# x folded into the first out-projection additions, a first step by rounded halves, and new turns of the out projection

## The chip, the cores and the metric

The kernel runs on one core of a Trainium2 chip. The metric is device time in microseconds (us) for one execution. TensorE is written PE, VectorE DVE, ScalarE ACT, GpSimd POOL and SyncE SP, as in the profile; the SP queue issues nearly all transfers.

## The reference

Shapes are 8 batches of 128 tokens with 512 features, 32 heads of 128.

```python
n = layernorm(x)
q = rmsnorm(n) * ln_w @ w_q.T ; k = ctx @ w_k.T ; v = ctx @ w_v.T     # 32 heads of 128
p = softmax(mask(q @ k.T + position_bias)) ; p = where(mask, p, 0)
x1 = x + tanh(g_xattn) * (n + (p @ v over heads) @ w_out.T)
y = layernorm(x1)
out = x1 + tanh(g_ffn) * (y @ W_base.T + b_base + top-2 routed low-rank experts of y)
```

## The kernel before, in words

Everything is float32 in effect: an operand is rounded to a first part (`_hi`, by ACT), the rest of it is a second part (`_lo`, by DVE or POOL), and a product is three matmuls, hi by hi, hi by lo, lo by hi (`three`, L1261 to L1263; in the out projection L1407, L1410, L1413).

**First stage.** The projections v, k and q are made in 12 groups, each by a seven-step Strassen scheme (steps P1, P2, P5, P6, P7, P4, P3) over four places t, and stored to HBM. The first step of group 0 is special, since nothing is loaded yet: its operands come in halves c (L293 for w on SP's queue, L702 for ctx on ACT's queue), ACT rounds each half (L624, L626), DVE takes the rests (L869, L872), and PE does the three products of a place together once w_lo and t_lo of the half are there. In each later group ACT also rounds the operands of the next group between its copies of finished sums out of PSUM (`keep_u2`, L671, on which step P7 waits).

**Second stage.** A loop runs over heads h. In pass h, PE makes the scores of head h + 2 (two halves of four batches, L1368), the out-projection tiles of an earlier turn of heads, the product of probabilities and v for head h (L1393, called attend here) and the transposes for head h + 1 (L1380). DVE adds the bias to scores (L1079), takes the maximum (L1086), waits for ACT's exponentials (L749), makes the scales (L1093, L1095), takes attn_lo (L1102), and adds out-projection tiles to `acc` (L1111). Each engine's order is written out by hand and is fixed.

**Turns.** `TURNS` groups the heads. When all heads of turn n are attended, each of the 8 batch tiles t of turn n is projected: three matmuls for each head of the turn, summed in one of two PSUM banks (t % 2), then added by DVE to `acc[:, t]`. The tiles of turn n are spread over the heads of turn n + 1 (`tiles_at`): half of a head's tiles before its first attend, half before its second. A tile may begin when the tile two before it has been added (`put_out_next`). The last turn is projected after the last head, in the tail (`last_out`).

**acc.** `acc` holds x, and is loaded by one transfer of 2 MB (L447), issued on SP's queue after all stores of the first stage. DVE then turns it into x times a factor minus a shift, in eight instructions at the end of heads 0 and 1 (`begin_sum`, L1122), and the additions follow.

**Tail.** For each tile: DVE adds the last turn's tile (`make_x1`, L1177) and takes statistics, POOL the power, ACT the normalised y, PE turns it and projects to experts and base, DVE finds the top two, ACT and POOL weigh them (L586 to L600), DVE makes hw (L1218), PE adds delta, DVE finishes (L1230), SP stores.

Of the kernel before, what the change touches and what calls it, by code (L numbers as in the profile page):

```python
# [14 lines left out]
B = 8  # L15
# [30 lines left out]
ACT_RING = 2  # L46


TURNS = (2, 2, 4, 4, 4, 4, 4, 4, 2, 2)
TURN_OF = [n for n, size in enumerate(TURNS) for _ in range(size)]  # L50
FIRST_OF = [sum(TURNS[:n]) for n in range(len(TURNS))]
LAST_TURN = len(TURNS) - 1
# [28 lines left out]
def program(nc, x, ctx, mask, gates, bias, ln_w, w_v, w_k, w_q, w_o, w_base, b_base, w_ag, w_b, out):  # L81
    with ExitStack() as stack:
# [83 lines left out]
        with ExitStack() as third:  # L166
# [41 lines left out]
        v_loaded = [sem(f"v_loaded{p}") for p in range(3)]  # L208
        bias_loaded = [sem(f"bias_loaded{p}") for p in range(2)]
        piece_loaded = [sem(f"piece_loaded{p}") for p in range(2)]  # L210
        mask_loaded, acc_loaded, ag_loaded, base_bias_loaded = (
            sem(n) for n in ("mask_loaded", "acc_loaded", "ag_loaded", "base_bias_loaded"))
        mask_made, bias_made, h_made, acc_begun = (sem(n) for n in ("mask_made", "bias_made", "h_made", "acc_begun"))
        scores_made, scores_biased, max_made = sem("scores_made"), sem("scores_biased"), sem("max_made")
        exp_made, sums_inverted, scale_made = sem("exp_made"), sem("sums_inverted"), sem("scale_made")
        probs_scaled, probs_turned, probsT_copied = (
# [66 lines left out]
        def _(sp):  # L283
# [7 lines left out]
            for c in range(2):  # L291
                at = slice(c * BANK, (c + 1) * BANK)
                sp.dma_start(w_raw[A11][:, at], w_v[0, A11, :, at]).then_inc(first_w_loaded[c], 16)  # L293
            load_w(0, A12)
            load_t(B21)
            load_w(0, A21)
# [84 lines left out]
            def wait_stored(g):  # L381

                for s in dve_stored + act_stored:
                    sp.wait_ge(s, 32 * (g + 1))

            def load_first():

                for i in range(STEPS):
                    sp.wait_ge(w_lo_made[i], GROUPS)
                    sp.wait_ge(t_lo_made[i], 1 if i == S_P1 else 2)  # L390
                wait_stored(X_FIRST)
                load_kq(0)
                load_bias(0)
                load_kq(1)
                load_bias(1)
                load_v(0)
                load_v(1)
                load_piece(0)
                load_piece(1)

            for g in range(GROUPS):
                if 0 < g < GROUPS - 1:
                    reload_w(g + 1, A22)
                    reload_w(g + 1, A12)
                for places in parts(g):
                    for t in places:
                        store_c11(g, t)
                    if g in (1, 2):
                        for n in range(4 * (g - 1), 4 * g):
                            load_x_tile(n)  # L410
                    if 3 <= g < 7:
                        for n in range(B + 2 * (g - 3), B + 2 * (g - 3) + 2):
                            load_x_tile(n)
                    if g == 8:
                        sp.wait_ge(x_turned, B)
                        sp.dma_start(mask8[:, :, :], mask).then_inc(mask_loaded, 16)
                    if g == GROUPS - 1 and places[0] == 0:
                        load_first()
                    if g == 0:
                        reload_w(1, A11)  # L420
                        reload_w(1, A21)
                    elif g + 2 < GROUPS:
                        reload_w(g + 2, A11)
                    if g == GROUPS - 1 and places[0] == 2:
                        load_bias(2)
                        load_kq(2)
                    for t in places:
                        store_c22(g, t)
                    if g == GROUPS - 1 and places[0] == 2:
                        load_bias(3)  # L430
                        load_kq(3)
                        load_v(2)
                    if g == 0:
                        reload_w(1, A22)
                    for t in places:
                        store_c21(g, t)
                    if g == 0:
                        reload_w(1, A12)
                    elif g + 2 < GROUPS:
                        reload_w(g + 2, A21)  # L440
                    for t in places:
                        store_c12(g, t)
                    if g == 0:
                        reload_w(2, A11)
                        reload_w(2, A21)

            sp.dma_start(acc[:, :, :], x.rearrange("b p d -> p b d")).then_inc(acc_loaded, 16)  # L447

            next_piece = 2
            for h in range(H):  # L450
                if 0 < h and h + 2 < H:
                    load_v(h + 2)
                while next_piece < len(split) and next_piece <= pieces_at(h)[-1] + 1:
                    load_piece(next_piece)
                    next_piece += 1
                if h + 4 < H:
                    load_bias(h + 4)
                if h == 4:
                    wait_stored(GROUPS - 1)
                    sp.dma_start(ag[:, :, :], w_ag.rearrange("p (c n) -> p c n", c=C)).then_inc(ag_loaded, 16)  # L460
                    sp.dma_start(b_base_sb[:, :], b_base.partition_broadcast(P)).then_inc(base_bias_loaded, 16)
                if h + 4 < H:
                    load_kq(h + 4)
# [156 lines left out]
        def _(act):  # L620
# [77 lines left out]
                    make_w_hi(0, i)  # L698
                    make_t_hi(0, i)

            for c in range(2):
                act.dma_start(t_raw[B11][:, c, :], ctx[B11, :, c, :]).then_inc(first_t_loaded[c], 16)  # L702
            first_hi(0)
            first_hi(1)
            first_forms(S_P2)
# [15 lines left out]
            for g in range(1, GROUPS - 1):  # L721
                if g > 1:
                    next_hi(g - 1, S_P3)
                for t in range(PLACES):
                    keep_p1(g, t)
                    if t == 1 and V_GROUPS <= g < X_FIRST:
                        copy_x(2 * (g - V_GROUPS))
                        copy_x(2 * (g - V_GROUPS) + 1)
                if g == 1:
                    for i in (S_P6, S_P4, S_P3):  # L730
                        next_hi(0, i)
                next_hi(g, S_P1)
                next_hi(g, S_P2)
                next_hi(g, S_P5)
                for t in range(PLACES):
                    keep_u2(g, t)
                for t in range(PLACES):
                    keep_u3(g, t)
                next_hi(g, S_P6)
                next_hi(g, S_P7)  # L740
                for t in range(PLACES):
                    make_c21(g, t)
                next_hi(g, S_P4)
# [121 lines left out]
        def _(dve):  # L865
# [237 lines left out]
                                  ALU.subtract).then_inc(attn_lo_made, 1)  # L1103

            def add_out(n, t):
                dve.wait_ge(out_projected, B * n + t + 1)
                if n == 0:
                    dve.wait_ge(acc_begun, t + 1)
                else:
                    dve.wait_ge(out_added, B * (n - 1) + t + 1)  # L1110
                dve.tensor_tensor(acc[:, t, :], out_bank[t % 2][:, :], acc[:, t, :], ALU.add).then_inc(out_added, 1)  # L1111

            def bias_and_max(h):
                for half in range(2):
                    add_scores_bias(h, half)
                    take_max(h, half)

            def begin_sum(t):

                dve.wait_ge(h_made, 3)  # L1120
                dve.wait_ge(acc_loaded, 16)
                dve.tensor_scalar(acc[:, t, :], acc[:, t, :], x_factor[:, t:t + 1], x_shift[:, t:t + 1],  # L1122
                                  ALU.mult, ALU.subtract).then_inc(acc_begun, 1)

            g = GROUPS - 1
            next_lo(g - 1, S_P4)
# [23 lines left out]
            for h in range(H):  # L1150
                before, after = tiles_at(h)
                ahead = 0 < h and h + 2 < H
                if ahead:
                    add_scores_bias(h + 2, 0)
                    take_max(h + 2, 0)
                if h > 0:
                    attn_rest(h - 1, 1)
                for n, t in before:
                    add_out(n, t)
                if ahead:  # L1160
                    prob_scales(h + 2, 0)
                attn_rest(h, 0)
                if ahead:
                    add_scores_bias(h + 2, 1)
                    take_max(h + 2, 1)
                    prob_scales(h + 2, 1)
                for n, t in after:
                    add_out(n, t)
                if h < TURNS[0]:
                    for t in range(HALF * h, HALF * (h + 1)):  # L1170
                        begin_sum(t)
            attn_rest(LAST, 1)

            def make_x1(t):
# [82 lines left out]
        def _(pe):  # L1257
# [20 lines left out]
            def first_products():  # L1278

                for c in range(2):  # L1280
                    pe.wait_ge(first_w_lo, c + 1)
                    pe.wait_ge(first_t_lo, c + 1)
                    for t in range(PLACES):
                        ins = three(chain[t][:, :], *operands(0, S_P1, t, c), start=c == 0, stop=c == 1)
                        if c == 1:
                            ins.then_inc(products, 1)

# [295 lines left out]
```

## Time and profile before

| | |
|---|---|
| time before, median of 3 | 860.68 us (859.33 to 862.74) |
| profiled execution | 860.5 us, span 858.7 us, granted clock 0.99 |
| PE busy | 832.9 us (97%) |
| DVE, ACT, POOL busy | 459.2, 427.2, 419.7 us |
| DMA | 149.62 MB, 174 GB/s over the span |

Times in the rows count from the start of the span. The profiled execution's 860.5 us is its span and 1.8 us around it. Busy PE is modelled: a 128x512 matmul shows 0.39 us, but follows the one before by less. PEclk is the share of the full clock granted to PE.

### The profile page before, as it was taken

The numbers are of one execution on the slowest core, as the hardware profiler recorded it, in microseconds if no ns is written. First come the engines' busy times: TensorE is split into PE (matmuls) and PEld (weight loads), VectorE is DVE, ScalarE is ACT, GpSimd is POOL, SyncE is SP. The second block draws the span as 40 slices with busy tenths as digits, with TensorE's granted clock in tenths as the row PEclk, the third lists the DMA queues.
The fourth block names the chain that finished last, engine by engine and source line by source line (L and its number), as shares of the span: only waits on it lengthen the run. The fifth ranks groups of instructions, "written<-read, shape, count | busy, mean of one in ns | idle before, by whom it ended". The sixth has DMA issues, their size and how long they took to land.

```text
span 858.7 us, 12552 instructions
## 1 busy us (share of the span) xinstructions
PE 832.9 (97%) x4338; PEld 703.5 (82%) x4338; DVE 459.2 (53%) x794; ACT 427.2 (50%) x1043; POOL 419.7 (49%) x301
## 2 busy tenths in 40 slices
PE   8999999999999999999999679999999999999997
PEld 6787888888888888888888568888888888888876
DVE  6865453424433583444334477676555655554674
ACT  5544453535445463534433456665666565544332
POOL 0185537162543536163423445765655555652465
PEclk9999999999999999999999879999999999999999
DMA  6555764636363544726266857855655565631011
GB/s 220 166 179 183 278 203 144 222 122 221 138 220 135 169 137 170 239 98 227 92 216 210 301 178 236 271 182 181 205 197 179 193 201 181 202 121 52 1 37 63
DMA packets 93135, 149.62 MB, mean 174 GB/s; under 512 B 7312, under 2 KB 44304, under 8 KB 93072
## 3 DMA queue, kind: packets, MB, share of 16 engines
q1 hardware_dynamic: 92784, 148.29, 51.0%
q8 instruction: 35, 0.57, 0.3%
q10 hardware_dynamic: 288, 0.52, 0.2%
q14 instruction: 28, 0.23, 0.1%
HBM read 96.36 MB, written 52.43 MB: 173 GB/s over the span
## 4 chain that ended last, share of the span: by engine, by line
PE 89%; DVE 5%; DMA 2%; issue 1%; ACT 1%; POOL 1%; SPq 0%; DVEq 0%; POOLq 0%; ACTq 0%
PE chain L1261 10%; PE chain L1263 10%; PE chain L1262 10%; PE extra L1261 8%; PE extra L1263 8%; PE extra L1262 8%; PE extra L1407 7%; PE extra L1413 6%; PE extra L1410 6%; PE chain L1393 6%; PE chain L1368 6%; PE extra L1380 3%; DMA acc<-in_x 1%; DMA w_raw<-in_w_v 1%; DVE w_lo L877 1%
## 5 line engine op out<-in xcount | busy, mean ns | idle before, releaser
L513 POOL TENSOR_TENSOR w_lo<-w_raw,w_hi 128x1024 fp32r<-128x1024 f32 x33 | 81.6, 2472 | 198.3 <-ACT w_hi L639 198.3
L749 ACT ACTIVATE probs<-probs,neg_max 128x128 f32<-128x128 f32 x256 | 99.4, 390 | 57.4 <-DVE neg_max L1086 57.4
L549 POOL TENSOR_TENSOR probs<-probs,prob_scale 128x512 f32<-128x512 f32 x64 | 66.9, 1046 | 85.5 <-DVE prob_scale L1095 85.1
L1407 PE MATMUL extra<-wo_hi,attn_hi 128*128 128x512 f32 x240 | 105.2, 438 | 2.8 <-DVE acc L1111 2.8
L1413 PE MATMUL extra<-wo_hi,attn_lo 128*128 128x512 f32 x240 | 101.8, 424 | 0.0
L1410 PE MATMUL extra<-wo_lo,attn_hi 128*128 128x512 f32 x240 | 101.7, 424 | 0.0
L639 ACT ACTIVATE w_hi<-w_raw 128x1024 fp32r<-128x1024 f32 x59 | 62.2, 1056 | 78.0 <-PE extra L1263 57.5
L541 POOL TENSOR_TENSOR full_bias<-mask_bias,pos_bias 128x1024 f32<-128x1024 f32 x32 | 76.4, 2389 | 50.1 <-DVE probs L1079 36.6
L1261 PE MATMUL chain<-t_hi,w_hi 128*128 128x512 f32 x256 | 100.0, 391 | 0.0
L1263 PE MATMUL chain<-t_hi,w_lo 128*128 128x512 f32 x256 | 99.6, 389 | 0.0
L1262 PE MATMUL chain<-t_lo,w_hi 128*128 128x512 f32 x256 | 99.6, 389 | 0.0
L1393 PEld LDWEIGHTS chain<-probsT,v 128*128 128x128 f32 x512 | 67.2, 193 | 16.1 <-issue 11.4
L1393 PE MATMUL chain<-probsT,v 128*128 128x128 f32 x512 | 68.4, 277 | 11.2 <-DVE attn_lo L1102 11.2
L1261 PE MATMUL extra<-t_hi,w_hi 128*128 128x512 f32 x192 | 74.9, 390 | 0.0
L1262 PE MATMUL extra<-t_lo,w_hi 128*128 128x512 f32 x192 | 74.7, 389 | 0.0
L1263 PE MATMUL extra<-t_hi,w_lo 128*128 128x512 f32 x192 | 74.7, 389 | 0.0
L1368 PE MATMUL chain<-kT,qT 128*128 128x128 f32 x512 | 68.1, 277 | 0.0
L941 DVE TENSOR_TENSOR dve_out<-kept_p,extra 128x512 f32<-128x512 f32 x48 | 32.3, 686 | 63.3 <-ACT kept_p L677 61.3
L935 DVE TENSOR_TENSOR dve_out<-extra,kept_p 128x512 f32<-128x512 f32 x48 | 33.1, 691 | 60.9 <-PE extra L1263 60.8
L1380 PE MATMUL extra<-ident,probs 128*128 128x128 f32 x256 | 65.3, 274 | 0.0
L1368 PEld LDWEIGHTS chain<-kT,qT 128*128 128x128 f32 x512 | 63.1, 194 | 0.2
L1111 DVE TENSOR_TENSOR acc<-extra,acc 128x512 f32<-128x512 f32 x72 | 49.4, 690 | 24.9 <-PE extra L1413 24.6
(154 smaller groups left out, 1847.1 us busy)
## 6 DMA issues: line engine op xcount, KB each, us to landing
kT<-k_scr SPq DMA_DIRECT2D x32, 512.0 KB, 3.8
qT<-q_scr SPq DMA_DIRECT2D x32, 512.0 KB, 4.7
v<-v_scr SPq DMA_DIRECT2D x32, 512.0 KB, 4.4
v_scr<-dve_out SPq DMA_DIRECT2D x48, 256.0 KB, 3.6
k_scr<-dve_out SPq DMA_DIRECT2D x48, 256.0 KB, 2.5
q_scr<-dve_out SPq DMA_DIRECT2D x48, 256.0 KB, 2.0
w_raw<-in_w_k SPq DMA_DIRECT2D x16, 512.0 KB, 4.7
w_raw<-in_w_q SPq DMA_DIRECT2D x16, 512.0 KB, 4.7
```

The costliest lines, as they stand in the source:

```text
L513: pool.tensor_tensor(w_lo[i][:, :], w_from[i][:, :], w_hi[i][:, :].bitcast(F32), ALU.subtract).then_inc(w_lo_made[i], 1)
L541: pool.tensor_tensor(full_bias[:, :, :], mask_bias[:, :, :], pos_bias[p][:, :].unsqueeze(1).broadcast_to([P, B, P]), ALU.add).then_inc(bia ...
L749: ins = act.activation(probs[p][:, b, :], probs[p][:, b, :], ACT.Exp, bias=neg_max[:, p, b:b + 1], scale=1.0, accum_out=sums[:, p, b:b + 1])
L1261: pe.matmul(to, lh, rh, start=start, stop=False, skip_group_check=True)
L1262: pe.matmul(to, lh, rl, start=False, stop=False, skip_group_check=True)
L1263: return pe.matmul(to, ll, rh, start=False, stop=stop, skip_group_check=True)
L1368: ins = pe.matmul(score[half][:, (b % HALF) * P:(b % HALF + 1) * P], qT[p][:, at], kT[p][:, at], start=True, stop=True)
L1380: ins = pe.transpose(turned[half][:, (b % HALF) * P:(b % HALF + 1) * P], probs[h % 2][:, b, :], ident[:, :])
L1393: ins = pe.matmul(attended[half][:, (b % HALF) * P:(b % HALF + 1) * P], v[h % 3][:, b, :], probsT[h % 2][:, b, :], start=True, stop=True)
L1407: pe.matmul(bank, ah[:, at], wh, start=first, stop=False, skip_group_check=True)
L1410: pe.matmul(bank, ah[:, at], wl, start=False, stop=False, skip_group_check=True)
L1413: ins = pe.matmul(bank, al[:, at], wh, start=False, stop=final, skip_group_check=True)
```

## The change

`TURNS` becomes 1, 1, 2, six times 4, 2, 1, 1. `begin_sum` goes: the first addition of a tile multiplies x by the factor while it adds (n = 0), the second subtracts the shift (n = 1). The load of `acc` becomes four transfers of two batches: pieces 0, 2 and 1 before the last stores of the first stage, piece 3 after them. The two halves of ctx are loaded on SP's queue, between the halves of w. PE's first step does the four hi by hi products of a half before it waits for the rests. In group 1, ACT's rounding for the next group's step P2 moves behind `keep_u2`.

```diff
-TURNS = (2, 2, 4, 4, 4, 4, 4, 4, 2, 2)
+TURNS = (1, 1, 2, 4, 4, 4, 4, 4, 4, 2, 1, 1)
@@ sync: first loads, then a piece of acc
                 sp.dma_start(w_raw[A11][:, at], w_v[0, A11, :, at]).then_inc(first_w_loaded[c], 16)
+                sp.dma_start(t_raw[B11][:, c, :], ctx[B11, :, c, :]).then_inc(first_t_loaded[c], 16)
...
+            def load_acc(i):
+                two = slice(2 * i, 2 * i + 2)
+                sp.dma_start(acc[:, two, :], x[two, :, :].rearrange("b p d -> p b d")).then_inc(acc_loaded[i], 16)
...
                         load_v(2)
+                        load_acc(0)
+                        load_acc(2)
+                        load_acc(1)
...
-            sp.dma_start(acc[:, :, :], x.rearrange("b p d -> p b d")).then_inc(acc_loaded, 16)
...
+                if h == 0:
+                    load_acc(3)
@@ scalar
-            for c in range(2):
-                act.dma_start(t_raw[B11][:, c, :], ctx[B11, :, c, :]).then_inc(first_t_loaded[c], 16)
...
-                next_hi(g, S_P2)
+                if g > 1:
+                    next_hi(g, S_P2)
                 next_hi(g, S_P5)
                 for t in range(PLACES):
                     keep_u2(g, t)
+                if g == 1:
+                    next_hi(g, S_P2)
@@ vector, add_out
                 if n == 0:
-                    dve.wait_ge(acc_begun, t + 1)
+                    dve.wait_ge(h_made, 3)
+                    dve.wait_ge(acc_loaded[t // 2], 16)
+                    ins = dve.scalar_tensor_tensor(out=acc[:, t, :], in0=acc[:, t, :], scalar=x_factor[:, t:t + 1],
+                                                   in1=out_bank[t % 2][:, :], op0=ALU.mult, op1=ALU.add)
                 else:
                     dve.wait_ge(out_added, B * (n - 1) + t + 1)
-                dve.tensor_tensor(acc[:, t, :], out_bank[t % 2][:, :], acc[:, t, :], ALU.add).then_inc(out_added, 1)
+                    if n == 1:
+                        ins = dve.scalar_tensor_tensor(out=acc[:, t, :], in0=out_bank[t % 2][:, :],
+                                                       scalar=x_shift[:, t:t + 1], in1=acc[:, t, :],
+                                                       op0=ALU.subtract, op1=ALU.add)
+                    else:
+                        ins = dve.tensor_tensor(acc[:, t, :], out_bank[t % 2][:, :], acc[:, t, :], ALU.add)
+                ins.then_inc(out_added, 1)
...
-                if h < TURNS[0]:
-                    for t in range(HALF * h, HALF * (h + 1)):
-                        begin_sum(t)
@@ tensor, first_products
                 for c in range(2):
+                    both = [operands(0, S_P1, t, c) for t in range(PLACES)]
+                    pe.wait_ge(first_w_hi, c + 1)
+                    pe.wait_ge(first_t_hi, c + 1)
+                    for t, ((lh, _), (rh, _)) in enumerate(both):
+                        pe.matmul(chain[t][:, :], lh, rh, start=c == 0, stop=False, skip_group_check=True)
                     pe.wait_ge(first_w_lo, c + 1)
                     pe.wait_ge(first_t_lo, c + 1)
-                    for t in range(PLACES):
-                        ins = three(chain[t][:, :], *operands(0, S_P1, t, c), start=c == 0, stop=c == 1)
+                    for t, ((lh, ll), (rh, rl)) in enumerate(both):
+                        pe.matmul(chain[t][:, :], lh, rl, start=False, stop=False, skip_group_check=True)
+                        ins = pe.matmul(chain[t][:, :], ll, rh, start=False, stop=c == 1, skip_group_check=True)
```

## Rows read from the trace of the kernel before

**Rows 1.** The waits of PE: us in total, times, longest us.
```profile
PE chain L1393 <- DVE attn_lo L1102: 11.2, 1, 11.2
PE extra L1407 <- DVE acc L1111: 2.8, 1, 2.8
PE chain L1261 <- ACT kept_u L671: 1.9, 1, 1.9
```

**Rows 2.** The chain that ended last, in order of time: start, us, what.
```profile
480.48 12.04 DMA acc<-in_x
```

**Rows 3.** Windows: length, busy us by engine, PEclk, DMA share, GB/s.
```profile
30.00:80.00 50.00, 47.19 (x206) 38.40 (x206) 32.24 (x34) 25.65 (x36) 31.15 (x12) 1.00 0.54 179
...
507.00:509.00 2.00, 0.77 (x3) 0.59 (x3) 1.97 (x5) 1.99 (x9) 0.00 (x0) 0.79 0.92 363
509.00:511.00 2.00, 2.00 (x9) 1.45 (x7) 1.86 (x4) 0.14 (x1) 1.43 (x2) 0.50 0.30 119
511.00:513.00 2.00, 2.00 (x11) 1.57 (x11) 0.19 (x1) 1.80 (x8) 2.00 (x1) 0.85 0.01 4
```

**Rows 4.** Timeline of PE in the first stage: start, us, instruction, idle before.
```profile
7.16 0.47 PE L1261 MATMUL chain<-w_hi,t_hi 128*128 128x512 f32 x1 [1.29 <-DVE t_lo L872]
...
71.57 0.47 PE L1261 MATMUL chain<-w_hi,t_hi 128*128 128x512 f32 x1 [1.91 <-ACT kept_u L671]
```

**Rows 5.** Timeline of ACT in the first stage.
```profile
5.59 0.61 ACT L626 ACTIVATE t_hi<-t_raw 128x512 fp32r<-128x512 f32 x1
...
68.94 1.06 ACT L639 ACTIVATE w_hi<-w_raw 128x1024 fp32r<-128x1024 f32 x1 [8.12 <-DMA w_raw<-in_w_v]
```

**Rows 6.** Timeline of DVE in the first step.
```profile
6.32 0.68 DVE L872 TENSOR_TENSOR t_lo<-t_raw,t_hi 128x512 fp32r<-128x512 f32 x1
...
15.63 0.69 DVE L935 TENSOR_TENSOR dve_out<-extra,kept_p 128x512 f32<-128x512 f32 x1 [0.67 <-PE extra L1263]
```

**Rows 7.** Timeline of PE around heads 1 and 4, and in the tail.
```profile
481.56 1.16 PE L1368 MATMUL chain<-kT,qT 128*128 128x128 f32 x8
...
526.74 1.05 PE L1393 MATMUL chain<-probsT,v 128*128 128x128 f32 x8
...
801.83 0.39 PE L1407 MATMUL chain<-wo_hi,attn_hi 128*128 128x512 f32 x1
...
803.19 0.39 PE L1407 MATMUL chain<-wo_hi,attn_hi 128*128 128x512 f32 x1
```

**Rows 8.** Timeline of POOL in head 1.
```profile
482.61 2.50 POOL L556 TENSOR_TENSOR wo_lo<-wo_raw,wo_hi 128x512 fp32r<-128x512 f32 x2
```

**Rows 9.** Timeline of SP's queue: the load of head 2's v is issued.
```profile
476.30 0.53 SPq L365 DMA_DIRECT2D v<-v_scr  x1
```

**Rows 10.** The DMA view, 476.2 to 476.8 us: issues, KB each, us to landing.
```profile
v<-v_scr SPq DMA_DIRECT2D x1, 512.0 KB, 8.0
```

**Rows 11.** Groups by line and form: count, busy us, mean ns, idle before.
```profile
L749 ACT ACTIVATE probs<-probs,neg_max 128x128 f32<-128x128 f32 x256 | 99.4, 390 | 57.4 <-DVE neg_max L1086 57.4
...
L1230 DVE SCALAR_TENSOR_TENSOR acc<-extra,gates_tanh,acc 128x512 f32<-128x512 f32 x8 | 6.0, 750 | 7.1 <-PE extra L1263 7.0
```

**Rows 12.** Timeline of DVE in heads 4 and 5.
```profile
525.55 0.69 DVE L1079 TENSOR_TENSOR probs<-chain,full_bias 128x512 f32<-128x512 f32 x1 [0.35 <-PE chain L1368]
...
533.78 0.68 DVE L1079 TENSOR_TENSOR probs<-chain,full_bias 128x512 f32<-128x512 f32 x1
```

**Rows 13.** Windows over head 31, before the tail.
```profile
793.09:800.37 7.28, 7.28 (x44) 6.29 (x42) 4.15 (x7) 1.72 (x3) 2.86 (x2) 1.00 0.00 0
```

**Rows 14.** Timeline of DVE after the last attend and in the tail.
```profile
801.28 0.69 DVE L1102 TENSOR_TENSOR attn_lo<-chain,attn_hi 128x512 fp32r<-128x512 f32 x1 [0.83 <-ACT attn_hi L774]
802.03 0.69 DVE L1177 TENSOR_TENSOR acc<-chain,acc 128x512 f32<-128x512 f32 x1
...
821.19 0.29 DVE L1218 TENSOR_TENSOR hw<-extra,route 128x128 f32<-128x128 f32 x1 [0.42 <-POOL route L600]
...
827.27 0.29 DVE L1218 TENSOR_TENSOR hw<-extra,route 128x128 f32<-128x128 f32 x1 [0.21 <-POOL route L600]
```

More of the change, by code:

```diff
@@ L210, in program @@
         piece_loaded = [sem(f"piece_loaded{p}") for p in range(2)]
-        mask_loaded, acc_loaded, ag_loaded, base_bias_loaded = (
-            sem(n) for n in ("mask_loaded", "acc_loaded", "ag_loaded", "base_bias_loaded"))
-        mask_made, bias_made, h_made, acc_begun = (sem(n) for n in ("mask_made", "bias_made", "h_made", "acc_begun"))
+        mask_loaded, ag_loaded, base_bias_loaded = (
+            sem(n) for n in ("mask_loaded", "ag_loaded", "base_bias_loaded"))
+        acc_loaded = [sem(f"acc_loaded{i}") for i in range(B // 2)]
+        mask_made, bias_made, h_made = (sem(n) for n in ("mask_made", "bias_made", "h_made"))
         scores_made, scores_biased, max_made = sem("scores_made"), sem("scores_biased"), sem("max_made")
@@ L1116, in bias_and_max @@
                     take_max(h, half)
[L1118 to L1123, printed above, removed]
             g = GROUPS - 1
```

## The prediction

> **What bounds the kernel now.** I read the page first: PE is busy 97% of the span, so time can come only from gaps on PE, from a low clock, or from work that moves between a stage where PE is full and one where it is not. The list of PE's waits names the gaps. Nearly all of it is two waits in heads 1 and 2, 11.2 us on attn_lo and 2.8 us on an addition to acc, and one of 1.9 us in the first stage on ACT's kept_u [rows 1]. The chain of work says what stands behind the first: the 2 MB load of acc, issued at 480.48 and landed 12.04 us later [rows 2]. DVE's `begin_sum` waits for it, and everything behind it on DVE. Third, the windows: PEclk falls to 0.50 after a gap of 2.8 us and is back some 3.3 us later [rows 1, 3]; the stage that holds the 1.9 us gap shows 1.00 throughout [rows 3].
>
> **The first step (gain 0.7).** PE starts at 7.16, when t_lo is done; ACT's t_hi of that half runs 5.59 to 6.20 [rows 4, 5]. Four hi by hi matmuls can thus start about 0.9 us earlier and then fill the time until t_lo (6.32 plus 0.68 [rows 6]). At one matmul per 0.227 us (six from 801.83 to 803.19 [rows 7]) they are 0.91 us, taken out of the work behind. What stands behind is DVE, which works without a break from about 16 us; its only idle stretch ahead of that is 0.67 us, on PE [rows 6]. DVE starts earlier by that much, no more, and P5 waits for DVE. Bounds 0 (if ctx, now behind w on one queue, lands later and shifts DVE) and 0.9. I take 0.7. ACT's two issues go, but ACT waits for the data anyway.
>
> **ACT's order in group 1 (gain 1.9).** Step P7 waited 1.91 us for kept_u [rows 4], because kept_u stood behind a rounding that waited 8.12 us for a reloaded w, until 68.94 [rows 5]. It moves ahead of that rounding, so P7 can begin when P6 ends. The rounding (1.06 us) then fits before `keep_u3`, which needs the first P7 place: six matmuls, 1.36 us. Bounds 1.5 and 1.9, since the other rounding ahead of kept_u still waits on POOL. I take 1.9.
>
> **Heads 1 to 3 (gain 7.5).** I walk this on the old clock, everything before it being only shifted. What is removed: the 12 us load from DVE's path and eight `begin_sum`. What is added: 24 matmuls (5.4 us) in head 1, taken from heads 2 and 3, and eight more additions there. The new form, scalar_tensor_tensor, was not run on these operands; bounds are 0.69, as a plain 128x512 sum shows [rows 14], and 0.75, the nearest row with the same form [rows 11]. I take 0.7 in a row of them.
>
> Head 1: scores for head 3 start at 481.56 [rows 7]. Tile 0 must wait for wo_lo: two take 2.50 us from 482.61, so the first is there at 483.86 [rows 8], 1.5 us after the scores. Now x. Head 2's v is issued at 476.30 and lands 8.0 us later, 484.3 [rows 9, 10]; from there to 492.5 the old queue moved 1 MB of stores and the 2 MB of acc [rows 2], so 512 KB cost 1.4 us. The pieces now stand right behind v, and land at about 485.7, 487.1 and 488.5; the third carries tiles 2 and 3. Tiles 0 and 1 are added until 487.1, PE does tiles 2 and 3, an attend and scores until 489.55, then tiles 4 and 5 with transposes until 491.6. DVE adds tiles 2 and 3 until 489.9. Only then come, in its fixed order, scales (0.3), attn_lo (0.65), bias and maximum (1.4), the wait for four exponentials (4 times 0.39 [rows 11]), scales (0.3) and the addition of tile 4: 494.8. Tile 6 waits for that, a gap of 3.2 us. After 2.8 us the clock fell [rows 1, 3], so I charge 1.6 us of half clock (half of 3.3). The rest of head 1, two tiles, two transposes and an attend, is 2.5 us: head 2 begins at 498.9.
>
> Heads 2 and 3 need only about 7.2 us of PE each: head 31's 7.28 us are 24 matmuls and two attends [rows 13], so 0.9 us for an attend, as much for a half of scores or the eight transposes, and 2.7 for twelve matmuls. DVE's loop is longer: 8.23 us with two additions (525.55 to 533.78 [rows 12]), and about 9.0 with four, since two of them partly fill a wait for ACT. From the first bias at 500.0 two loops end at 518.0; head 4's first tile waits for the last addition but one, 517.35, and takes 1.45 us. The attend of head 4 starts at 518.8 instead of 526.74 [rows 7]: 7.9 us. DVE enters heads 4 to 7 with less lead, and its loop of 8.23 is longer than PE's 7.2 there, too; 0.4 us of it comes back. Gain 7.5. Bounds: 11.5 if clock and pieces do better than charged, 3 if pieces come as late as in the fourth rival below.
>
> Queues: SP issues three loads ahead of the last stores; nobody waits for those stores before head 4. What stands behind acc (scores' k and q for head 4) has the same bytes ahead of it as before. On DVE the new wait for a piece stands ahead of head 3's scales, and so of POOL's scaling and the transposes; that is in the walk.
>
> On splitting a load, the Trainium skill ("DMA: Bandwidth & Descriptors", Rules for kernel authors) wants 1 MiB or more per DMA for full bandwidth, and its section on the anatomy of one DMA gives some 2.0 us fixed for each; an estimate by that page is 3.2 us for each piece in series, third piece at 493.9, and a sum about 5 us worse. The row on v (8.0 us for 512 KB, with others in flight behind it) can't decide it.
>
> **The end (loss 7.3).** With turns 2, 1, 1, head 30 projects 8 tiles of two heads (48 matmuls for 24), head 31 8 tiles of one (24 for 24), and the tail 24 for 48. So 24 matmuls, 5.4 us, move ahead of the last attend. There PE is full: 7.28 of 7.28 us [rows 13]. In head 31 tiles are now short. After an attend DVE's attn_lo comes first: the last attend ends at 800.37 [rows 13] and its attn_lo runs 801.28 to 801.97, 1.6 us later [rows 14]. The first addition ends 0.7 us after that, at 2.3; two tiles of 0.7 us are done before, and the third waits 0.95 us. That happens after both attends ahead of such tiles: 1.9 us. What does the tail give back? Its first addition (802.03) follows attn_lo, which ends at 801.97, and so does not start earlier [rows 14]. Then the loop from hw to hw takes 6.08 us, and both times hw was waiting for POOL's route [rows 14], whose chain holds no out projection. So nothing. Loss 7.3; bounds 5.1 (no stalls, 0.3 given back) and 8.5 (a stall lowers the clock).
>
> **Sum.** 0.7 + 1.9 + 7.5 - 7.3 = 2.8 us saved of the execution's own 860.5, which lies 0.2 below the median: **857.7 us**. A measurement of this kernel can tell about 0.5%, 4.3 us, from no change; the forecast is inside it.
>
> **Rivals.**
> 1. The tail gives the 24 matmuls back: PE was the limit there. For: in two loops of the tail PE is also nearly without gaps. Against: hw waits for POOL [rows 14]. Then 5.4 us less: 852.3. Chance 0.10.
> 2. Heads 1 to 3 run closer to PE's pace: pieces land early, the gap stays under 2.8 us, the clock holds. For: no clock loss at 1.9 us [rows 3]. Against: DVE's loop of 8.23 [rows 12]. 4 us more gain: 853.7. Chance 0.23.
> 3. Slower: the clock stays low through heads 1 to 3. There are gaps in each of them (1.5, 3.2, and some 1.3 in heads 2 and 3), and PE's 24 us of work there would take 48 from 483.9; head 4 would start some 7 us after the old one, and the sum is about 872. For: 2.8 us were enough [rows 1, 3]. Against: the other gaps are shorter than 1.91. It decides from 3 us of work at half clock beyond what I charge (no gain), and 7 us make it slower by 0.5%. Chance 0.10.
> 4. Each piece of x pays its own start: at a quarter of the 12.04 us [rows 2], 3.0 us for each behind v, the third lands at 493.3, 4.8 us late, and DVE's loop with it: 862.5. For: nothing between v and acc was seen alone. Against: acc's 2 MB fit the 8.2 us. By the page named above this is the likelier course. Chance 0.15.
> The forecast itself has 0.42, with a range of its own of 855 to 860.5.
>
> **How the numbers follow.** Faster by over 0.5% (below 856.4): rival 1 (0.10), most of 2 (0.20) and the low end of the forecast (0.10), 0.40. Slower by over 0.5% (above 865): most of rival 3, 0.10. Within: 0.50. The range of 852 to 863 holds the forecast and rivals 2 and 4, about half of rival 1, and leaves out rival 3.
>
> **What would show it.** Right: acc landing no longer ends an idle stretch of DVE over 2 us; one gap of about 3 us on PE in head 1, before tile 6, with PEclk at 0.5 behind it; the wait on kept_u gone; head 4's attend about 10.5 us earlier than before (2.6 of it from the first stage); the last attend ending only some 3 us earlier than 800.37, and the time from there to the end as before. Wrong: a tail shorter by several us, heads 30 and 31 growing by less than 5 us, or PEclk under 1 in several stretches between heads 1 and 4.

## The result, and the profile after

858.15 us (median of 20 runs, 855.54 to 861.14) against 859.79 (20 runs, 858.56 to 862.74): ratio 0.9976, 95% interval 0.9966 to 0.9987. The change saves 1.6 us, less than the 0.5% named above. The profiled execution after took 858.14 us with a span of 856.4, against 858.7 before: 2.3 us less.

The waits of PE after, the longest first (us in total, times, longest us). The waits on attn_lo (11.2) and on kept_u (1.9) [rows 1] are gone. That on an addition to acc (2.8) is now one of 3.7, ahead of tile 6, and several smaller ones have come:

```profile
PE extra L1424 <- DVE acc L1122: 4.2, 2, 3.7
PE extra L1424 <- DVE acc L1127: 2.6, 2, 1.4
...
PE extra L1424 <- POOL wo_lo L566: 1.5, 1, 1.5
PE extra L1424 <- DVE acc L1131: 1.4, 3, 0.6
...
PE extra L1272 <- DVE t_lo L898: 1.1, 1, 1.1
```

The timeline of PE after, at the marks by which the two traces are laid side by side: P5 and P3 of group 0, P7 of group 1, scores of head 3, tile 6, and the attends of heads 4 (first half), 29 (second half) and 31 (the last). Scores and attends come in groups of eight; here and in experiment 1 a shorter count is a group that the view's window cuts:

```profile
18.59 0.47 PE L1272 MATMUL extra<-w_hi,t_hi 128*128 128x512 f32 x1 [0.54 <-issue]
...
42.10 0.47 PE L1272 MATMUL extra<-w_hi,t_hi 128*128 128x512 f32 x1 [0.74 <-issue]
...
69.41 0.39 PE L1272 MATMUL chain<-w_hi,t_hi 128*128 128x512 f32 x1
...
479.23 0.94 PE L1385 MATMUL chain<-kT,qT 128*128 128x128 f32 x7
...
493.04 0.50 PE L1424 MATMUL extra<-wo_hi,attn_hi 128*128 128x512 f32 x1 [3.71 <-DVE acc L1122]
...
517.20 1.05 PE L1410 MATMUL chain<-probsT,v 128*128 128x128 f32 x8
...
774.73 1.05 PE L1410 MATMUL chain<-probsT,v 128*128 128x128 f32 x8
...
797.46 1.05 PE L1410 MATMUL chain<-probsT,v 128*128 128x128 f32 x8
```

Before, P3 stood at 42.22, P7 at 71.57 [rows 4], scores and head 4 at 481.56 and 526.74 [rows 7], the last two marks at 784.08 and 799.56. By stretches:

| stretch | before, us | after, us | saved |
|---|---|---|---|
| start to P3 of group 0 | 42.22 | 42.10 | 0.1 |
| to P7 of group 1 | 29.35 | 27.31 | 2.0 |
| to the scores of head 3 | 409.99 | 409.82 | 0.2 |
| to the attend of head 4 ("heads 1 to 3") | 45.18 | 37.97 | 7.2 |
| to the second attend of head 29 | 257.34 | 257.53 | -0.2 |
| to the last attend | 15.48 | 22.73 | -7.25 |
| to the end of the span | 59.14 | 58.94 | 0.2 |
| sum | 858.7 | 856.4 | 2.3 |

So the small difference is two large ones that cancel. Inside heads 1 to 3 the windows after (length, busy us of PE, PEld, DVE, ACT, POOL, PEclk, DMA share, GB/s) show the new gap and the clock behind it, 0.61 and 0.54, where the lower of its two levels (1.2 of 2.4 GHz) is 0.50; the mean of the stretch rose from 0.81 to 0.96:

```profile
489.00:491.00 2.00, 0.33 (x2) 0.00 (x0) 0.29 (x2) 1.92 (x9) 1.03 (x1) 1.00 1.02 382
491.00:493.00 2.00, 0.00 (x0) 0.00 (x0) 1.97 (x4) 0.00 (x0) 1.90 (x2) 1.00 1.13 331
493.00:495.00 2.00, 1.96 (x6) 1.55 (x7) 0.80 (x2) 0.59 (x1) 0.45 (x1) 0.61 1.08 387
495.00:497.00 2.00, 2.00 (x9) 1.78 (x8) 1.33 (x2) 0.01 (x1) 0.00 (x0) 0.54 0.57 229
497.00:499.00 2.00, 2.00 (x16) 1.86 (x15) 0.68 (x1) 1.12 (x2) 0.37 (x1) 1.00 0.07 20
```

DVE's timeline after shows why: x is waited for twice, briefly, and the addition that frees tile 6's bank (492.25) stands behind inverse sums that wait 1.71 us for exponentials:

```profile
483.02 1.41 DVE L1122 SCALAR_TENSOR_TENSOR acc<-acc,x_factor,extra 128x512 f32<-128x512 f32 x2 [0.68 <-DMA acc<-in_x]
485.63 1.41 DVE L1122 SCALAR_TENSOR_TENSOR acc<-acc,x_factor,extra 128x512 f32<-128x512 f32 x2 [1.21 <-DMA acc<-in_x]
...
490.95 0.18 DVE L1104 RECIPROCAL sums_inv<-sums 128x4 f32<-128x4 f32 x1 [1.71 <-ACT probs L760]
491.17 1.16 DVE L1106 TENSOR_TENSOR prob_scale<-sums_inv,row_scale 128x4 f32<-128x4 f32 x1
492.25 1.39 DVE L1122 SCALAR_TENSOR_TENSOR acc<-acc,x_factor,extra 128x512 f32<-128x512 f32 x2
```

### The profile page after: what moved, and what is told of

Same layout as the page of the kernel before. It is cut to its first block, busy times and chain, and to the rows that moved or that the text cites. A ratio compares the mean times of both kernels' runs of the same rounds, so it can differ in the third digit from the quotient of the medians.

```text
span 856.4 us, 12595 instructions
## 1 busy us (share of the span) xinstructions
PE 833.7 (97%) x4338; PEld 700.8 (82%) x4338; DVE 465.3 (54%) x802; ACT 426.9 (50%) x1043; POOL 419.2 (49%) x301
## 4 chain that ended last, share of the span: by engine, by line
PE 86%; DVE 5%; ACT 2%; issue 2%; DMA 2%; POOL 1%; SPq 1%; DVEq 0%; POOLq 0%; ACTq 0%
PE chain L1272 10%; PE chain L1274 10%; PE chain L1273 10%; PE extra L1272 8%; PE extra L1274 8%; PE extra L1273 8%; PE extra L1424 6%; PE extra L1430 6%; PE extra L1427 6%; PE chain L1410 5%; PE chain L1385 5%; PE extra L1397 3%; ACT probs L760 1%; DMA acc<-in_x 1%; DMA t_raw<-in_ctx 1%
## 5 line engine op out<-in xcount | busy, mean ns | idle before, releaser
L1424 PE MATMUL extra<-wo_hi,attn_hi 128*128 128x512 f32 x248 | 108.3, 437 | 9.6 <-DVE acc L1122 4.2
L1430 PE MATMUL extra<-wo_hi,attn_lo 128*128 128x512 f32 x248 | 105.0, 424 | 0.0
L1427 PE MATMUL extra<-wo_lo,attn_hi 128*128 128x512 f32 x248 | 104.6, 422 | 0.0
L1424 PEld LDWEIGHTS extra<-wo_hi,attn_hi 128*128 128x128 f32 x248 | 47.0, 190 | 20.1 <-DVE acc L1122 4.9
```

The costliest lines, as they stand in the source:

```text
L1424: pe.matmul(bank, ah[:, at], wh, start=first, stop=False, skip_group_check=True)
L1427: pe.matmul(bank, ah[:, at], wl, start=False, stop=False, skip_group_check=True)
L1430: ins = pe.matmul(bank, al[:, at], wh, start=False, stop=final, skip_group_check=True)
```

## The experiments

Each ratio is to the kernel before, on the same chip, with its 95% interval. Experiments 1 to 4, 5 to 8 and 9 to 12 ran on three chips, where the kernel before took 860.76, 860.40 and 860.00 us. "The stretch" is that of heads 1 to 3 in the table above, always from the first scores of head 3 to the first attend of head 4. It is read from one profiled execution of each kernel, and such readings scatter: the changed kernel and experiment 1 have the same orders and turns up to there, and show 37.97 and 36.36 us. A difference in it of less than some 1.6 us therefore shows nothing.

**1 and 2. The turns.**

```diff
-TURNS = (1, 1, 2, 4, 4, 4, 4, 4, 4, 2, 1, 1)
+TURNS = (1, 1, 2, 4, 4, 4, 4, 4, 4, 2, 2)     # experiment 1
+TURNS = (2, 2, 4, 4, 4, 4, 4, 4, 2, 2)        # experiment 2
```

In experiment 1 the last turn has the other buffers, so the tail's yT_lo lies in those of the turn before it.

> The changed kernel with the last four heads in turns of 2, 2 again, as before the change; everything else of the change stays. Theory (the 24 matmuls of 0.23 us that the shorter last turn pulls ahead of the last attend, and two stalls behind them, are paid in full, and the tail gives nothing back): 7.0 us come back, 858.15 - 7.0 = 851.2 us, ratio to the kernel before 0.990; the last attend starts about 7 us earlier than in the changed kernel (797.46 to 790.5) and the time from there to the end is 58.9 to 59.2 us. Rival (the tail runs shorter with one head to project, so the ending cost nothing net): the last attend starts earlier, but the time behind it grows by as much, 858 us, ratio 0.998.

> The changed kernel with all turns as before (2, 2, 4 x 6, 2, 2): the folded additions, x in pieces, the first step and ScalarE's order stay. Theory (what made heads 1 to 3 shorter is that the load of x no longer ends a wait of VectorE; the turns of one head at the start add nothing to it): scores of head 3 to attend of head 4 takes 38 us or less, as in the changed kernel (37.97), because VectorE has eight additions of 0.7 us less to do there; with the old ending the whole takes 851 us or less, ratio 0.990 or below. Rival (the early turns make the gain, by giving TensorE matmuls in heads 0 and 1 that keep its clock up): without them the granted clock in heads 1 to 3 falls back to about 0.8, the stretch takes 42 to 45 us, and the whole 855 to 858 us, ratio 0.995 to 0.998.

Experiment 1: 851.51 us, 0.9893 (0.9876 to 0.991). PE's timeline there has the second attend of head 29 and the last attend (below); with the end of the span (848.5) they give 15.47 us for the ending, as before, and 59.2 for the tail: 7.26 us come back and the tail takes 0.26 of them. The tail rival fell.

```profile
773.83 0.27 PE L1410 MATMUL chain<-probsT,v 128*128 128x128 f32 x1
...
789.30 0.27 PE L1410 MATMUL chain<-probsT,v 128*128 128x128 f32 x1
```

Experiment 2: 851.37 us, 0.988 (0.9863 to 0.9897), the same time as experiment 1; its stretch is 38.03 us (480.87 to 518.90) where that of experiment 1 is 36.36. The early turns bring nothing that these runs can tell. The clock did fall without them, to a mean of 0.87, but not for lack of projections: scores of head 4 wait for their queries, with a DMA share of 1.01 to 1.08 in each window of 5 us from 480 to 500. PE's timeline of experiment 2:

```profile
494.05 0.58 PE L1385 MATMUL chain<-kT,qT 128*128 128x128 f32 x1 [8.55 <-DMA qT<-q_scr]
```

**3. ScalarE's order alone**, in the kernel before.

```diff
-                next_hi(g, S_P2)
+                if g > 1:
+                    next_hi(g, S_P2)
                 next_hi(g, S_P5)
                 for t in range(PLACES):
                     keep_u2(g, t)
+                if g == 1:
+                    next_hi(g, S_P2)
```

> The kernel before with ScalarE's order in group 1 alone changed (the rounding of the second product's weight half goes behind the kept partial sums). Theory: step P7 of group 1 starts 2.1 us earlier after the first step (50.7 us behind P5's first matmul of group 0 in place of 52.87), nothing later takes it back, 857.7 us, ratio 0.9975. Rival (later stages wait for loads or stores that come no earlier, so the 2 us turn into a wait behind): ratio 0.9995 to 1.0.

858.35 us, 0.997 (0.9956 to 0.9984). P3 to P7 takes 27.32 us (43.75 to 71.07) in place of 29.35: 2.0 us, kept to the end, as the theory had it.

**4. The context halves issued by GpSimd**, in the changed kernel (the two loads move from SyncE's queue to the head of GpSimd's program).

> The changed kernel with its two loads of the first context halves issued by GpSimd in place of SyncE, so that SyncE issues the weights of the second product third and not fifth. Theory (the first step gained only 0.1 us because the loads behind it came 0.85 us later): the weight half of P2 is rounded at about 7.8 us in place of 8.56, the 1.11 us wait of TensorE ahead of P2 is gone, P5 of group 0 starts at 17.7 in place of 18.59, and the whole is 0.9 us shorter, 857.3 us. Rival (VectorE's own work sets P5's start, whatever lands when): P5 still starts at 18.5 and the time stays 858.1 us.

860.66 us, 0.9995 (0.9983 to 1.0008), slower than the changed kernel: both expectations missed. The loads landed 7.3 us after their issue (median), against 4.3 from SyncE in the changed kernel and 4.8 from ScalarE in experiment 12, where SyncE issues the same other loads beside them. ACT's rounding of the first context half starts at 8.20 in place of 4.75. That answers another question than the one asked; experiment 12 asks it again. ACT's timeline of experiment 4:

```profile
8.20 0.63 ACT L637 ACTIVATE t_hi<-t_raw 128x512 fp32r<-128x512 f32 x1 [3.81 <-DMA t_raw<-in_ctx]
```

**5. x behind the keys of head 4**, in the kernel of experiment 2: the four `load_acc` stand behind `load_kq(4)`.

> The kernel of the second experiment (all turns as before, 851.4 us) with the four pieces of x issued behind the keys and queries of head 4 in head 0, later than in any kernel so far. In that experiment scores(4,0) waited 8.55 us for qT with the DMA engines full from 480 to 500 us, and the stretch from the scores of head 3 to the attend of head 4 took 34.86 us. Theory (x stood ahead of the keys in the queue, 2 MB or about 5.5 us at the 360 GB/s of those slices, and nobody needs x before head 2): the wait falls to about 3 us, the stretch to about 31 us, the whole to 848 us, ratio 0.985. Rival (the same bytes are needed by head 2 either way, so the first additions wait for x as long as the scores did for qT): stretch 34 to 35 us, 851 us, ratio 0.988.

849.13 us, 0.9873 (0.9856 to 0.9889). The 34.86 us quoted there end one attend too early, at head 3; to head 4 they are 38.03, and the expectations, shifted alike, are 34 us and 37 to 38. Measured: 36.63, which the scatter does not tell from 38.03. The wait for qT fell to 3.48 us, but x now stood ahead of the next piece of w_o: ACT waited 6.7 us for it in its fixed order, head 4's exponentials came late, and PE waited 2.38 us for an addition. Neither account holds as written, and the intervals of experiments 2 and 5 overlap.

**6. Two additions ahead of the inverse sums**, in the changed kernel.

```diff
+                early = after[:2] if len(after) > 2 else []
+                for n, t in early:
+                    add_out(n, t)
                 if ahead:
                     prob_scales(h + 2, 1)
-                for n, t in after:
+                for n, t in after[len(early):]:
```

> The changed kernel (858.15 us) with one order of VectorE changed: where a half head has more than two additions (head 1 alone), the first two stand ahead of the second half's inverse sums and not behind them. Theory (the 3.71 us wait of tile 6 is only this order: its bank is freed by an addition that stands behind inverse sums that wait 1.71 us for the exponentials): the wait falls below 1 us, the granted clock stays at 1.00 through heads 1 to 3, the stretch from the scores of head 3 to the attend of head 4 falls from 37.97 to 33 to 34.5 us, the whole to 854 us, ratio 0.9935. Rival (the inverse sums come 1.4 us later, so the next head's transposes wait for them): stretch 36.5 to 38 us, 857 to 858 us, ratio 0.997 to 0.998.

854.13 us, 0.9931 (0.9916 to 0.9946); the stretch is 33.17 us (480.11 to 513.28) at a mean clock of 1.00, and tile 6 no longer waits over 0.5 us, as the theory had it. The window of the stretch and PE's line of tile 6 in experiment 6:

```profile
480.11:513.28 33.17, 28.25 (x185) 24.10 (x183) 26.76 (x50) 19.68 (x67) 20.52 (x16) 1.00 0.95 323
```

```profile
490.34 0.50 PE L1428 MATMUL extra<-wo_hi,attn_hi 128*128 128x512 f32 x1 [0.42 <-DVE acc L1122]
```

DVE's timeline of experiment 6 has the same additions, now where DVE used to wait:

```profile
489.55 1.40 DVE L1122 SCALAR_TENSOR_TENSOR acc<-acc,x_factor,extra 128x512 f32<-128x512 f32 x2
491.43 0.18 DVE L1104 RECIPROCAL sums_inv<-sums 128x4 f32<-128x4 f32 x1 [0.48 <-ACT probs L760]
```

**7. x late**: the changed kernel with its four `load_acc` at the old place of the single load.

> The changed kernel with the loads of x back at the place that the single load had before (behind the stores of the first stage, about 481 us), still in four pieces and still folded. Theory (with a first turn of one head the first addition is due at 483 us, so the early place is what makes these turns possible): the first addition waits until about 490 us, the clock falls, heads 1 to 3 take 7 to 9 us more than 37.97, the whole 865 to 867 us, ratio 1.007 and slower than before. Rival (the folding alone makes the gain and the place of the loads counts little): 858 to 859 us, ratio 0.998.

860.37 us, 1.0005 (0.9991 to 1.0019): about 2.4 us more than the changed kernel by the two ratios, but the stretch is only 0.55 longer (38.52), within the scatter. The theory, 7 to 9 us, fell, and the rival (858 to 859 us) was nearer, though the time lies 1.4 us above it: the first addition waited 2.29 us for x, until 486.21, and the later waits shrank (tile 6: 2.63 for 3.71). In these traces 0.85 of the rest is a later P3 (42.95).

**8. A last turn of four heads**, against experiment 2: turns 2, 2 and seven times 4, with yT_lo placed as in experiment 1.

> The kernel of the second experiment (851.4 us) with the last turn made longer and not shorter: 2, 2, then seven turns of 4, so that the tail projects four heads for each tile and not two. Theory (with two heads TensorE is already full in the tail, 6.00 of 6 us in most of its steps before, so the 48 further matmuls of 0.23 us are only moved): the last attend starts 10.8 us earlier and the tail is 10.8 us longer, 851.4 us within 1 us, ratio 0.988. Rival (each step of the tail is set by VectorE's and GpSimd's chain of 6.05 us, and TensorE has room): the tail grows by less than 5 us, 845 us, ratio 0.982.

848.70 us, 0.987 (0.9853 to 0.9888). From head 4 to the last attend it takes 262.19 us against 272.99 in experiment 2, 10.8 less; the tail takes 68.3 against 59.2, 9.1 more. So the tail has room for 1.7 of the 10.8 us: nearer the theory, which had none, though the time lies between the two.

**9 and 10. The folding alone, and the early load alone**, in the kernel before. Experiment 9 has the changed `add_out` and no `begin_sum`; experiment 10 has the changed `load_acc` calls, and `begin_sum` waits for its own piece.

> The kernel before with the folding alone: x enters in the additions of the first turn and its shift in those of the second; x is loaded as one piece at its old place, turns, first step and ScalarE's order are those of before. Theory (what held heads 1 to 3 was that eight scalings of x stood ahead of VectorE's work for heads 1 and 2 and waited for x, so taking them out of that queue is enough, whatever the load's place): the 11.2 us wait for attn_lo and the 2.8 us wait for acc are gone, a wait of 6 to 8 us for the keys of head 4 comes in their place, scores of head 3 to attend of head 4 takes 37 to 38.5 us in place of 45.18, the whole 853 us, ratio 0.992. Rival (one load lands too late for the first addition in head 2, so early pieces are needed as well): stretch 42 us or more, 857 to 859 us.

> The kernel before with the load of x alone changed: four pieces at the changed kernel's early places, but the eight scalings of x (0.39 us each) stay where they were, and so do turns, first step and ScalarE's order. Theory (the folding is what pays; the scalings wait for pieces that land at 485.7 to 488.5 us in place of 492.5, so 4 to 5 us of the wait go, and then the keys of head 4 are late): stretch 40 to 42 us in place of 45.18, the whole 856 to 857 us, ratio 0.995. Rival (the early place is what pays and the folding only saves VectorE time beside other work): stretch 37 to 38 us, 853 us, ratio 0.992.

Experiment 9: 852.29 us, 0.9917 (0.9901 to 0.9934), stretch 36.24 (483.21 to 519.45). Experiment 10: 853.25 us, 0.9937 (0.9915 to 0.9958), stretch 37.77 (481.65 to 519.42). Of 9 the theory was right and of 10 the rival: either part alone takes some 7 to 9 us from the stretch of 45.18, and both together no more (36.36 and 38.03 in experiments 1 and 2). With the folding alone PE waits for queries again; with the early load alone the scalings wait only for their own piece, and PE waits for the attn_lo behind them 5.16 us in place of 11.22 [rows 1]. PE's timeline, of experiment 9 and then of experiment 10:

```profile
495.60 0.80 PE L1368 MATMUL chain<-kT,qT 128*128 128x128 f32 x2 [7.76 <-DMA qT<-q_scr]
```

```profile
490.55 2.05 PE L1403 MATMUL chain<-probsT,v 128*128 128x128 f32 x8 [5.16 <-DVE attn_lo L1112]
```

**11 and 12. What the runs point to.** Experiment 11: the changed kernel with turns 1, 1, 2, seven times 4, and the order of experiment 6 wherever two or more additions follow the attend (`len(after) > 1`). Experiment 12: that, and the context halves issued by ScalarE as before the change.

> The changed kernel with what the runs so far point to: turns of 1, 1, 2 and seven times 4, and in every head with two or more additions behind the attend the first two stand ahead of the second half's inverse sums. Theory (the separate effects add up): from 854.1 us, 7.0 less for the ending, 1.7 less for the last turn of four, and 1 to 3 less for heads 2 and 3, whose additions now fill VectorE's 1.72 us wait for the exponentials: 843 to 845 us, ratio 0.981. Rival (heads 2 and 3 have too little for TensorE, its clock falls there, and the longer last turn is paid in the tail): 847 us or more, ratio 0.985.

> The kernel of the eleventh experiment with the loads of the first context halves issued by ScalarE again, as before the change, the first step still by rounded halves. Theory (the change's first step lost what it gained because SyncE issues the weights of the second product behind two more loads, and they land 0.85 us later): the weight half of P2 is rounded at 7.75 us in place of 8.5, TensorE's wait ahead of P2 falls from 0.7 to 1.2 us to under 0.3, P5 of group 0 starts at 17.9 to 18.2 us and not at 18.6 to 19.3, the whole 0.6 us shorter than the eleventh, ratio about 0.9807. Rival (the first weight half lands 1.3 us later when four loads share the engines, which gives the same away): P5 at 18.6 or later, no difference.

Experiment 11: 842.61 us, 0.9804 (0.9789 to 0.9819); stretch 29.91, clock 1.00. The separate effects add up; the time is a little below the 843 to 845 expected. Experiment 12: 841.62 us, 0.9801 (0.9783 to 0.9818), 2% below the kernel before and the fastest here; the gap to experiment 11 is too small for its runs, but its trace shows the step: the weight half of P2 is rounded at 7.64 (8.56 in the changed kernel), PE's wait ahead of P2 is gone, and P5 starts at 17.78. ACT's and then PE's timeline of experiment 12:

```profile
7.64 1.06 ACT L648 ACTIVATE w_hi<-w_raw 128x1024 fp32r<-128x1024 f32 x1 [0.30 <-DMA w_raw<-in_w_v]
```

```profile
17.78 0.47 PE L1277 MATMUL extra<-w_hi,t_hi 128*128 128x512 f32 x1 [0.38 <-issue]
```

## Why the prediction held, and where a term was off

857.7 us forecast, 858.15 measured. That they lie 0.45 us apart is in part luck. The saving was 1.6 us (by the interval 1.1 to 2.9) where 2.8 was forecast, and the forecast started from an execution of 860.5 us, 0.7 above the median of the 20 measured later. By its steps, in the profiled pair:

- **First step, 0.7: mis-sized, 0.1 measured.** The step said that ACT's two issues go and "ACT waits for the data anyway". It looked at the first halves and not at what is queued behind them: SP issues a load every 0.44 to 0.48 us, and the weights of P2 went from third to fifth place, so that ACT rounded them at 8.56 (before: 7.75) and PE waited 1.11 us ahead of P2. Giving the two issues back (experiment 12) brought P5 to 17.78 (before: 18.70). One pair is also a poor measure here: P3 starts at 42.50 us on average in the eight traces with the changed first step (the changed kernel, experiments 1, 2, 5 to 8, 11) and at 43.01 in the four with the old one (before, 3, 9, 10), 0.5 us apart. But two of these four, 3 and 9, began with the slow matmuls told of at the end, and stand at 43.75 and 43.81; the other two, 42.22 and 42.25, lie within the 42.05 to 42.95 of the eight. No run has the new first step alone, so what it earns stays open. The Trainium skill ("DMA: Bandwidth & Descriptors", Issuing engines are not separate DMA queues) says that all these loads run on the same engines and interleave, and that a second issuer only saves the time to issue. The traces of the changed kernel and of experiment 12 agree with both halves: issued by two engines, the first weight half is rounded later (4.95 in experiment 12, 3.74 in the changed kernel), and the load behind comes earlier by two issues.
- **ACT's order, 1.9: measured 2.0**, alone (experiment 3) as in the change.
- **Heads 1 to 3, 7.9 less 0.4 given back: measured 7.2 less 0.2.** With the first stage 2.3 us earlier the walk put the third piece of x at 486.2, the gap ahead of tile 6 at 3.2 us, head 2 at 496.6, the loop at 9.0 and the attend of head 4 at 516.5; the trace has 485.6, 3.7, 497.2, 8.95 and 517.2. The gaps of some 1.3 us in heads 2 and 3 came too (1.22 and 1.37), at a granted clock of 1.00. The walk does not say which part earns this, and experiments 2, 9 and 10 do: the wait for x ends by the folding or by the early load, the second of them adds nothing, and the early turns add nothing that shows. With these turns the gap ahead of tile 6 comes next; without them it is a load for head 4, late while the DMA engines are full from 480 to 500 us.
- **The end, 7.3: measured 7.25, less 0.2 from the tail** (experiment 1: 7.26 and 0.26). The terms hold as well. The five half-head attends from head 29 on start at 784.08, 787.71, 792.28, 795.93 and 799.56 before, and at 774.73, 781.08, 788.37, 792.91 and 797.46 after. So both intervals of head 30 grow by 2.72 us, together 24 matmuls of 0.227 us. Those of head 31 hold as many matmuls as before and grow by 0.89 and 0.92 us, near the 0.95 forecast for a stall. The profile shows only 0.64 us idle, since it counts from the modelled end of the matmul before; from start to start it is 1.02 us, where 0.23 is usual:

```profile
790.41 0.39 PE L1430 MATMUL extra<-wo_hi,attn_lo 128*128 128x512 f32 x1
791.43 0.50 PE L1424 MATMUL extra<-wo_hi,attn_hi 128*128 128x512 f32 x1 [0.64 <-DVE acc L1131]
```

- **Rivals.** The tail gave nothing like 5.4 us (first). The clock did fall (second), but only behind tile 6 (third); experiment 6 removes that one gap, and the clock holds, which is worth the 4 us that the second rival named. Pieces did not pay 3.0 us each (fourth): the waits for the first and the third piece end 2.6 us apart, 1.3 us a piece. By the Trainium skill ("DMA: Bandwidth & Descriptors", Anatomy of one DMA) the estimate was 3.2 us for each in series. That section states its fixed part of some 2.0 us for a transfer that GpSimd issues; these pieces were issued by SyncE within 2.2 us, landed 8.8 us after their issue (median), and so were in flight together. In the trace the estimate does not hold.

## What to carry to other kernels

A change near 0 can be two large ones: cut the two traces at common marks before judging any part; here a good 9 us at the front hid 7 us lost at the back. When the long wait on a load went, the next load in the same full queue took its place (experiments 2, 5 and 9), so two cures for one wait did not add; what paid further was the fixed order of an engine, with work that is ready placed ahead of work that still waits. The tail, where PE is busy 5.3 to 6.0 us of each 6 in the kernel before while hw waits for POOL, gave back 0.2 us when it lost 5.4 us of matmuls, and paid 9.1 when it got 10.8 more. So work was better left there than pulled into heads 30 and 31, where PE was full.

## What the hardware showed beside that

The first matmuls do not run equally fast in every execution. In the profile of the kernel before, the matmuls behind the first (7.16 [rows 4]) took 0.39 to 0.40 us; in that of experiment 3, whose first step is the same, they took 0.63 us until 10.3 us, and P3 started 1.5 us later; experiment 9 shows the same. That is as long as behind tile 6 in the changed kernel (0.63 us from 494.60 on, at a granted clock of 0.54 to 0.61), but the windows show a granted clock of 1.00 there in both profiles, so the cause stays open. The second matmul in PE's timeline of experiment 3:

```profile
7.71 0.63 PE L1265 MATMUL chain<-w_lo,t_hi 128*128 128x512 f32 x1
```

The same two loads took longer when GpSimd issued them: 7.3 us from issue to landing (experiment 4), against 4.8 from ScalarE with the same other loads beside them (experiment 12) and 4.3 from SyncE in the changed kernel.
